# Splitting images into leading part and rest pixel by pixel, and reading the expert numbers in two places

**Profiler page.** One profiled execution on the slowest core, in us unless ns is written; L12 is line 12 of the kernel. 1 busy time (PEld: TensorE's weight loads), 2 busy tenths in 40 slices (PEclk: granted clock), 3 DMA queues, 4 the chain that ended last, 5 costly groups with the idle time before them and its releaser, 6 DMA issues. The chain is left out here.

```text
span 1632.7 us, 35152 instructions
## 1 busy us (share of the span) xinstructions
PE 1466.0 (90%) x9238; PEld 1309.5 (80%) x9239; DVE 995.7 (61%) x3187; ACT 734.5 (45%) x1848; POOL 511.2 (31%) x554
## 2 busy tenths in 40 slices
PE   6699999399999999925999999995999999999997
PEld 4689999266666666625888989895999999999997
DVE  4454443366565556535676767765677777777775
ACT  3333433376666666512555555553333333333332
POOL 2233322026555555650000000000443344443432
PEclk9857767599989899956999999998999999999998
DMA  6457674564444444422333333332233333333331
GB/s 155 109 121 175 163 184 125 135 164 144 136 131 145 141 133 139 152 81 64 97 99 99 101 99 96 101 99 86 84 101 98 100 97 98 98 100 100 100 99 52
DMA packets 189257, 187.82 MB, mean 115 GB/s; under 512 B 26766, under 2 KB 180284, under 8 KB 189212
## 3 DMA queue, kind: packets, MB, share of 16 engines
q1 hardware_dynamic: 157788, 141.22, 30.2%
q0 software_dynamic: 19328, 37.51, 8.4%
q10 hardware_dynamic: 12096, 8.54, 2.1%
HBM read 105.43 MB, written 81.75 MB: 115 GB/s over the span
## 5 line engine op out<-in xcount | busy, mean ns | idle before, releaser
L1549 POOL DMA_INDIRECT yy<-ys,sluc x180 | 186.0, 1033 | 79.6 <-issue 42.9
L1573 ACT ACTIVATE sgs<-ps_g 128x512 f32<-128x512 f32 x135 | 80.6, 597 | 280.9 <-PE ps_u L42 280.9
L1545 POOL COPY sluc<-gidx 128x4 uint32 (+1 forms) x45 | 9.4, 209 | 600.9 <-DVE gidx L1597 409.9
L842 POOL DMA_INDIRECT xs<-x2r,slu x180 | 179.0, 995 | 55.4 <-issue 52.9
L1678 PE MATMUL ps_d<-late,ph 128*128 128x384 f32 x540 | 157.7, 360 | 1.8 <-DVE oo L1636 1.8
L42 PE MATMUL ps_g<-xah,late 128*128 128x256 f32 x540 | 142.7, 286 | 11.7 <-DVE xbh L1611 11.7
L42 PE MATMUL ps_u<-xah,late 128*128 128x256 f32 x540 | 141.6, 284 | 0.0
L42 PE MATMUL ps_img<-tokh,late 96*98 96x192 f32 x512 | 136.1, 361 | 5.7 <-DVE late L449 5.7
L1618 DVE TENSOR_TENSOR pm<-sgs,ps_u 128x512 f32<-128x512 f32 x135 | 92.8, 688 | 78.3 <-ACT sgs L1573 66.1
L1680 PE MATMUL ps_d<-late,pl 128*128 128x192 f32 x540 | 135.9, 252 | 0.0
L42 PEld LDWEIGHTS ps_img<-tokh,late 96*98 96x98 f32 x512 | 113.5, 266 | 6.1 <-DVE late L449 6.1
(11 more groups left out here) (307 smaller groups left out, 4326.2 us busy)
## 6 DMA issues: line engine op xcount, KB each, us to landing
xt<-xs SPq DMA_DIRECT2D x186, 96.0 KB, 1.9
ys<-y SPq DMA_DIRECT2D x186, 96.0 KB
img<-in_x SPq DMA_DIRECT2D x48, 196.0 KB
img<-in_x SPq DMA_DIRECT2D x48, 189.0 KB
h<-hbuf SPq DMA_DIRECT2D x45, 192.0 KB, 2.7
kqvo<-kqvo SPq DMA_DIRECT2D x45, 192.0 KB
h<-h2s SPq DMA_DIRECT2D x45, 192.0 KB, 2.4
h2c<-h SPq DMA_DIRECT2D x45, 192.0 KB, 2.3
```

What stands on the lines that cost most here:

```text
L842: nc.gpsimd.indirect_dma_start(scratch["xs"], bass.IndirectOffsetOnAxis(ap=slu[b][:, j:j + 1], axis=0), x2r[b][:, j // 2, :], None).then_i ...
L1545: nc.gpsimd.tensor_copy(slu[b][:, :], gidx[:, bass.ds(c, 1), :].rearrange("p c k -> p (c k)")).then_inc(s_slu, 1)
L1549: nc.gpsimd.indirect_dma_start(yy[b][:, j, :], None, scratch["ys"], bass.IndirectOffsetOnAxis(ap=slu[b][:, j:j + 1], axis=0)).then_inc(s_y ...
L1573: nc.scalar.activation(sg[m][:, :], ps_g[m][:, :], ACT.Silu).then_inc(s_sg, 1)
```

**Old kernel.**

| | us |
|---|---|
| median of 3 executions | 1646.89 (1645.19 to 1647.55) |
| the profiled execution, own time | 1634.52 |
| its span | 1632.7 |
| TensorE busy in the span | 1466.0 (90%) |
| VectorE busy | 995.7 (61%) |
| ScalarE busy | 734.5 (45%) |
| image products `ps_img`, busy by record | 136.1 + 91.9 in 768 matmuls |
| rounding the images, ScalarE L356 | 45.0 in 16 |
| their rests, VectorE L449 | 54.6 in 16 |

**Task.**

```python
def _patchify(x):
    B, C, H, Wd = x.shape
    nh, nw = (H // PH, Wd // PW)                      # PH = PW = 16
    x = x.reshape(B, C, nh, PH, nw, PW)
    x = x.transpose(0, 2, 4, 3, 5, 1)
    return x.reshape(B, nh * nw, PH * PW * C)
patches = _patchify(x)
out = jnp.einsum('bnp,pd->bnd', patches, W) + b
...
probs = jax.nn.softmax(x @ router_w, axis=-1)
gates, idx = jax.lax.top_k(probs, TOPK_ROUTED)        # 2 of 8
...
routed = jnp.einsum('bse,bsed->bsd', dense_g, expert_out)
return alpha * shared + (1.0 - alpha) * routed
```

**Modification.** The leading part and the rest of an image are no longer copies of all its pixels in the image's order (patch rows, then 224 pixels). They hold only the 8 pixels that a partition contracts, pixel by pixel: 8 blocks of 196 patches. ScalarE and VectorE read 1568 values per partition 64 bytes apart and write them contiguously, where they went over 3136 contiguous ones. The stationary operand of a product is then 98 contiguous values; before they lay 64 bytes apart. The clearing of the last 8 pixels of each buffer, and the wait for it, are gone. In the expert stage the numbers for the gate and up products are read ahead of these, and those for the down product ahead of that one, in the same third of a turn; before, both were read ahead of gate and up.

```diff
-        wide = SIDE * SIDE * PX
-        imh, iml = ([W["late"][0:96, n * wide:(n + 1) * wide].rearrange("p (n w) -> p n w", n=SIDE) for n in (k, k + 2)]
+
+        wide = 8 * NPATCH
+        imh, iml = ([W["late"][0:96, n * wide:(n + 1) * wide].rearrange("p (j n) -> p j n", j=8) for n in (k, k + 2)]
...
-        s_edge = sem("image_edges_cleared")
...
+        def pixels(c):
+
+            return img[c % 2][:, :, :].rearrange("p n w -> p (n w)").rearrange("p (n j) -> p j n", j=PX)[:, 0:8, :]
+
...
-            sp.wait_ge(s_edge, 1)
...
-                nc.scalar.activation(imh[c % 2], img[c % 2][:, :, :], ACT.Copy).then_inc(s_imh, 1)
+                nc.scalar.activation(imh[c % 2], pixels(c), ACT.Copy).then_inc(s_imh, 1)
...
-
-            nc.vector.memset(img[0][:, :, SIDE * PX - 8:SIDE * PX], 0.0)
-            nc.vector.memset(img[1][:, :, SIDE * PX - 8:SIDE * PX], 0.0).then_inc(s_edge, 1)
...
-                nc.vector.tensor_tensor(iml[c % 2], img[c % 2][:, :, :], imh[c % 2].bitcast(F32), ALU.subtract).then_inc(s_iml, 1)
+                nc.vector.tensor_tensor(iml[c % 2], pixels(c), imh[c % 2].bitcast(F32), ALU.subtract).then_inc(s_iml, 1)
...
-                        pxh, pxl = (x[:, 7 * g:7 * g + 7, :].rearrange("p n (w j) -> p n w j", j=PX)[:, :, :, j] for x in (hi, lo))
+                        pxh, pxl = (x[:, j, 98 * g:98 * g + 98] for x in (hi, lo))
...
-            held = []
-
-            def load_experts(i):
-
-                held[:] = [pe.value_load(turn_e[0:1, use, bass.ds(i, 1)], min_val=0, max_val=NE ** TURN - 1) for use in range(2)]
+
+
+            held = {}
+
+            def load_experts(use, i):
+
+                held[use] = pe.value_load(turn_e[0:1, use, bass.ds(i, 1)], min_val=0, max_val=NE ** TURN - 1)
...
             def gate_up(t, b, r):
-
-                if (b + GATE_UP) % TILE_RING == 0 or not held:
-                    load_experts(r + (b + GATE_UP) // TILE_RING)
+                if (b + GATE_UP) % TILE_RING == 0 or 0 not in held:
+                    load_experts(0, r + (b + GATE_UP) // TILE_RING)
...
             def down(t, b, r):
-                if isinstance(t, int) and t == PAIRS - 1:
-                    load_experts((t + DOWN) // TILE_RING)
+                if (b + DOWN) % TILE_RING == 0 or 1 not in held:
+                    load_experts(1, r + (b + DOWN) // TILE_RING)
```

**Outcome.** Faster: a run takes 3.3% less time than it did.

| | before | after |
|---|---|---|
| median, us | 1646.04 (1634.67 to 1647.55) | 1590.01 (1577.55 to 1597.93) |
| ratio | | 0.9667, 95% interval 0.9578 to 0.9756 |
| span of the profiled execution | 1632.7 | 1595.7 |

The change makes the kernel faster by 3.3%. The two profiled executions differ by 37.0 us and the medians by 56; the table of stages shows why. A stage is bounded here by the first instruction of the next one: the first `ps_x` product opens the attention stage, the first `ps_xT` after the cast of `turn_e` the expert stage, the first `ps_g` the last one.

What follows compares the result with a forecast made beforehand. The image stage was taken as paced by loading weights 64 bytes apart, then by DMA transfers. Savings of 44 (twelve slots) + 5 (first four) + 10 (expert reads) = 59 us gave 1588 us, range 1558 to 1622.

Steps and rivals of the forecast that it cites:

- The copies: Image stage, ScalarE and VectorE: the copies of an image halve and lie off the path.
- the floor of a slot: Image stage: DMA engines are busy 0.70 of 15.7 us, 11 us, and their work stays, so slots take about 12 us.
- The main cause: Image stage: loading weights 64 bytes apart paces 48 products; contiguous, 0.095 instead of 0.17 us each, 3.6 us less per slot.
- The clock: Image stage: products no longer leave the array half idle, so the clock should not fall to 0.50; more gain, unsized.
- The slot of 12 us: Image stage: twelve slots with table units fall from 15.7 to about 12 us, 3.7 us less each, 44 us.
- The first slots: Image stage: the first four slots, with waits of their own, give about 5 us.
- The expert reads: Expert stage: parted, the second read can hide behind queued products; 0.3 us a turn over 31 turns, 10 us.
- The strongest way to slower: Slow pixel-strided reads on ScalarE and VectorE hold up each slot, both expert reads stall in full: 1665 us; slower 0.04.

**Why the prediction was right, and what it had wrong.**

The prediction was 1588 us, and 1590.01 was measured. Its main terms hold with their sizes. The copies, and the reason for the floor of a slot, it had wrong, and they would have mattered for a better layout. That it came within 2 us is in part luck: the first four slots and the twelve behind them each gave some 2 us less than expected, the expert stage 3 us more, and single executions lie further apart than that (1577.55 to 1597.93).

In what follows, a slot is the work of one image in the image stage. There are sixteen; slots 4 to 15 also carry four units of table products.

**The main cause.** The image stage was paced by the load of the stationary operand, whose 98 columns lay 64 bytes apart. Made contiguous, the 48 products of an image take 4.46 us instead of 8.47 in a slot at a granted clock of 1.00, and the stage ends 44.6 us earlier, at 266.8 us instead of 311.4. With half the values copied as in the change, but weights 32 bytes apart, three products took 0.55 us at a clock of 1.00 instead of 0.27, and the stage ended at 317.3 us: the smaller copies give nothing, the contiguous weights give all. The prediction read this from two windows in the trace of before that held 14 records each at a granted clock of 1.00 and of 0.50. Only the window at 1.00 bears it out, where the same product with contiguous weights takes 0.09 us. At 0.50 a product takes 0.17 us with contiguous weights too (8.27 us for 48, in slot 4 of the kernel after), so that window tells nothing of the weights.

The page SBUF — State Buffer of the Trainium skill says, in its section Door 1: The DMA port swizzle, that full bandwidth needs at least two accesses to each 16-byte line. By that rule, the traces agree for weights: at a clock of 1.00, 0.09 us a product at 4 and 8 bytes, 0.17 to 0.18 at 16, 32 and 64.

**The clock.** The prediction expected that it would no longer fall to 0.50. Over ten slots (5 to 14) the mean went from 0.73 to 0.97, but this held only in part. In slot 4 it was 0.50 through all 48 products, which took 8.27 us instead of 8.54, and in slots 11 and 13 it was 0.50 when they began, so that they took 5.6 us. With the two expert reads put back together and the same image code, three of the ten slots ran their products at 0.50, at 8.27 us each; the mean was 0.83 and the stage ended at 273.4 us instead of 266.8. For a clock that stays at 0.50 the prediction had reckoned with 0.16 us a product; 0.17 was measured.

Two different stretches came before such falls. In the kernel before, the clock fell in each slot although TensorE was busy for all of 151.2 us; with weights 32 bytes apart it did the same, at a mean of 0.71. With fast products it fell in these ten slots only after waits: before each of the six falls in three traces (two in the kernel after, three with the reads put back, one with pixels in pairs) TensorE had been busy for 0.01 to 1.14 of 2 us. Not each wait was followed by a fall: two windows with 1.03 and 1.08 us in the kernel after stayed at 1.00. With all but two images' reads left out there were hardly any waits, and the clock was 1.00 in all ten slots. That the waits bring the clock down is borne out by this, but was not shown for each fall; if they do, they cost more than their own length.

The account of a slot, which went from 15.1 to 11.4 us in the mean: the 48 products take 3.8 us less (4.7 in the mean of ten slots, after 8.5); the rest of TensorE's work, 15.1 - 8.5 = 6.6 us before and 9.9 - 4.7 = 5.2 after, 1.4 less by the clock; waits that were not there before give 1.5 us back. A table product of 384 columns shows the share of the clock by itself: it took 0.32 us at 0.50 and takes 0.175 at 1.00.

**The slot of 12 us.** Twelve slots were to lose 3.7 us each, 44 us in all. Over ten of them the loss was 3.73 us; slot 4 lost 0.2, at its clock of 0.50, and from the start of slot 15 to the end of the stage 4.4 were lost, together 41.9. The slot was 11.4 us and not 12 because the sum began with a single slot of 15.7 us, where the mean of ten was 15.1. The reason given for the floor was only half right. It said that transfers, 0.70 of one slot of 15.7 us or 11 us, would set the slot. Over ten slots they fill 0.68 of 15.12 before, 10.3 us, and 0.85 of 11.39 after, 9.7 us: less than the slot. The rest comes from the copies.

**The copies, the step that failed.** They were said to halve and to lie off the path. On ScalarE they took 2.93 us after 2.81, on VectorE 2.86 after 3.42, for half the values: read 64 bytes apart one by one, a value costs 1.87 and 1.83 ns, against 0.90 and 1.09 ns in contiguous order. And they came onto the path: in ScalarE's trace the squares and the table copies stand behind the image's copy, and an image that comes late and is copied for 2.9 us holds them up, and TensorE with them. The run that kept pixels in pairs shows the price: products as fast, transfers the same, copies of 1.58 and 1.79 us, slots of 10.1 instead of 11.4 us, the stage 16.4 us shorter, 1566.0 us for the kernel. TensorE waited for 0.3 us a slot there instead of 1.5. It takes both causes at once: with all but two images' reads left out, it waited for 0.1 us and slots took 9.5 us in spite of copies of 2.9 us. The page Vector Engine (DVE) Microarchitecture Reference of the Trainium skill, section 5.2 Measured stream behaviour on trn2, gives the full rate, 1.054 ns a column, to runs of two adjacent words and more, and 1.73 ns where one source takes single words 4 KiB apart, 1.6 times as much. By that rule the trace agrees: VectorE took 1.79 us in runs of two and 2.86 in single values, 1.6 times, though these lie only 64 bytes apart.

**The first slots.** The prediction gave 5 us to the first four slots. The trace has 2.8 us less at the start of slot 4 (105.8 instead of 108.6). In slots 2 and 3 the clock was at 0.50 and the products took 8.3 and 8.1 us instead of 8.6 and 8.4. In slots 0 and 1 they took 8.2 and 6.0 us instead of 8.6 and 8.5; the profile gives a clock of 1.00 there, but the trace has no clock records before 75 us, so that this figure does not bear on the pace.

**The expert reads.** 0.3 us a turn, 10 us in all, were predicted (a turn is three pairs of token tiles). A turn before stalls TensorE once for 1.15 us (927.68 to 928.88 less the usual 0.05); after the change it stalls twice, for 0.43 and 0.34 us, so that 0.38 us a turn or 12 us in 31 turns are saved. The turns themselves say the same: 11.93 us each before, 11.55 after, in the middle of the stage. The stage became 12.9 us shorter, and 10.9 in the run that had this part alone. With the reads put back together and the new image layout kept, the stage lasted 395.6 us. That parted reads hide behind queued products fits this, but what happens in TensorE's sequencer was not tested by itself.

**The strongest way to slower** was that strided copies hold up each slot, and that both expert reads stall in full. The first half came true, at a smaller price: 1.3 us a slot, not enough to outweigh the 5.2 us that TensorE's work lost. The second did not: two stalls of 0.43 and 0.34 us came in place of one of 1.15.

**What stays open.** The attention stage has the same instructions in all these kernels and lasted between 435.4 and 455.9 us in the eight traces: 435.4 in that of the kernel before, 455.9 in that of the kernel after, with a granted clock of 0.85 and 0.81. So the two traces differ by only 37.0 us where the medians differ by 56. The slower stage goes with a lower clock. Six traces of other variants lie between the two, at 441 to 454 us, variants with the new image layout and with the old; what sets the clock there in one execution was not found. For the same reason the 21 us by which the median fell with the expert reads alone, against 10.9 in its trace, cannot be split further. In the image stage, why the clock fell after some waits and not after others was not found either.

**What to carry to other kernels.**

When a matmul takes the same time at both levels of the clock, look at the address step of its stationary operand: here, at a granted clock of 1.00, steps of 4 and 8 bytes cost 0.09 us a product of 192 columns and steps of 16 bytes and more 0.17 to 0.18. At 0.50 contiguous weights cost 0.17 us as well, so the gain is had only where the clock is up. When a layout is turned to please TensorE, somebody else makes the wide steps; runs of two adjacent values on both sides cost neither TensorE nor VectorE anything here, and ScalarE 5% (1.58 us instead of 1.50). A copy that is off the path in a slow slot is to be reckoned again for the fast one, together with what stands behind it in its engine's order. The waits that it causes are to be reckoned with the clock: in six cases here a wait was followed by a stretch at 0.50.

**What the runs showed of the hardware that was not expected.**

- The pace of products with 98 stationary columns in fp32r by the distance of these columns, at a granted clock of 1.00: 4 bytes 0.09 us, 8 bytes 0.09, 16 bytes 0.18, 32 bytes 0.18, 64 bytes 0.17. It is a step, not a slope. At 0.50: 4 bytes 0.17, 32 bytes 0.19, 64 bytes 0.17.
- The granted clock fell in a stretch where TensorE had no gap at all (151.2 us busy of 151.2, mean 0.73, weights 64 bytes apart), and with contiguous weights it fell after waits (busy for 0.90 of 2 us, then 0.50 through the next image).
- A copy on ScalarE of 96 x 1568 values took 1.50 us from runs of eight or four values, 1.58 from runs of two and 2.93 from single ones 64 bytes apart; the subtraction on VectorE 1.79, 1.79 and 2.86.
- Two register reads on TensorE in succession stalled it by 1.15 us; with ten products between them, by 0.43 and 0.34. One read is recorded with 0.3 us.
